# Causal attention: value matmuls cut at the PSUM bank instead of in equal shares

### Which function is being tuned?

```python
q = rope((x @ Wqa @ Wqb).reshape(b, s, 16, 16))
k, v = ...                                   # 4 key heads, each repeated for 4 query heads
scores = einsum('bqhd,bkhd->bhqk', q, k) * scale
scores = where(causal, -inf, scores)         # keys later than the query
w = softmax(scores)
out = einsum('bhqk,bkhd->bqhd', w, v).reshape(b, s, 256)
x = x + out @ Wout + bout
```

### What does the change do?

The causal value pieces were equal shares of the queries in units of 128, one for each score unit of the next block; a share that crossed column 512 was cut there. After, each piece runs to the end of its PSUM bank (column 512 or 1024). Blocks 0 to 3 have two pieces, the others one; with four units the pieces go with units 0 and 2, with two units with 0 and 1 (block 3) or 0 alone (block 4), and the other units have none. The last block's piece and the first attention are as before. `plan` is computed from the new steps.

```diff
+def causal_piece(j, share, shares):
+
+    banks = cut([], P * j, N)
+    turns = [shares * n // len(banks) for n in range(len(banks))]
+    return banks[turns.index(share)] if share in turns else None
...
         for u, (j, heads, _) in enumerate(todo_s):
             of_block = through[j] - (through[j - 1] if j > 0 else 0)
             share = u - (through[j] - of_block)
-            lo = P * (j - 1) if causal else 0
-            at = [lo + (N - lo) // P * part // of_block * P for part in (share, share + 1)]
+            if causal:
+                piece = causal_piece(j - 1, share, of_block) if j > 0 else None
+                steps.append((u, j - 1, *piece) if piece else (u, None, 0, 0))
+                continue
+            at = [N // P * part // of_block * P for part in (share, share + 1)]
             steps.append((u, j - 1, *at) if j > 0 else (u, None, 0, 0))
```

### Where does the old version spend its time?

One profiled execution on the slowest core, in us unless ns is written; L12 is line 12 of the kernel. 1 busy time (PEld: TensorE's weight loads), 2 busy tenths in 40 slices (PEclk: granted clock), 3 DMA queues, 4 the chain that ended last, 5 costly groups with the idle time before them and its releaser, 6 DMA issues. The chain is left out here.

```text
span 1218.7 us, 17905 instructions; the slowest of 8 cores (1184.5 to 1218.7 us)
## 1 busy us (share of the span) xinstructions
PE 940.9 (77%) x6828; PEld 391.0 (32%) x6828; DVE 889.1 (73%) x1645; ACT 507.3 (42%) x539; POOL 397.4 (33%) x439
## 2 busy tenths in 40 slices
PE   5815066998989898888899774767699999998743
PEld 3412022333333333333333232533233333332332
DVE  5602279997979899898999446874778887874187
ACT  1501201544545445445455651222046666656411
POOL 3101312645646455545644542012001111111220
PEclk9967587998989989899999896875689999998866
DMA  7998982418162332517121223014522322301121
GB/s 155 115 157 125 233 108 36 74 37 117 37 101 54 69 51 59 95 37 118 37 63 36 83 61 113 35 52 98 121 40 49 49 50 50 49 17 50 58 72 70
DMA packets 84634, 92.41 MB, mean 76 GB/s; under 512 B 28872, under 2 KB 55832, under 8 KB 84324
## 3 DMA queue, kind: packets, MB, share of 16 engines
q1 hardware_dynamic: 79786, 85.53, 38.0%
q10 hardware_dynamic: 4266, 5.47, 1.6%
q0 software_dynamic: 496, 0.26, 0.1%
HBM read 64.10 MB, written 25.96 MB: 74 GB/s over the span
## 5 line engine op out<-in xcount | busy, mean ns | idle before, releaser
L1133 ACT ACTIVATE Aprob<-Asc 128x1024 f32<-128x1024 f32 x256 | 261.6, 1025 | 294.1 <-DVE Asc L1192 293.0
L1145 DVE TENSOR_REDUCE Amx<-Amp 128x1 f32<-128x512 f32 x464 | 306.7, 682 | 44.0 <-PE Amp L1286 36.5
L1081 POOL TENSOR_TENSOR Anear<-Agates,tabs 128x484 f32<-128x484 f32 (+2 forms) x256 | 240.1, 940 | 231.2 <-DVE Asc L1192 203.8
L1280 PE MATMUL Amp<-AKA,AQA 99*128 99x512 bf16 (+5 forms) x636 | 187.7, 340 | 63.2 <-DMA AKA<-rows 35.0
L1145 DVE TENSOR_REDUCE Cmx<-Cmp 128x1 f32<-128x512 f32 (+3 forms) x276 | 174.6, 661 | 42.6 <-PE Cmp L1274 24.4
L1133 ACT ACTIVATE Cprob<-Csc 128x1024 f32<-128x1024 f32 (+4 forms) x176 | 150.0, 872 | 120.6 <-PE Csc L1242 120.2
L1192 DVE TENSOR_TENSOR Asc<-Asc,Anear 128x484 f32<-128x484 f32 (+2 forms) x256 | 154.0, 602 | 44.0 <-PE Asc L1250 29.4
L1321 PE MATMUL Aop<-Aprob,AVA 128*32 128x256 f32 x2048 | 168.5, 404 | 8.9 <-ACT Aprob L1133 8.3
L1250 PE MATMUL Asc<-AQA,AKA 99*128 99x512 bf16 (+9 forms) x704 | 160.3, 332 | 7.3 <-ACT Aprob L1133 6.7
L1280 PEld LDWEIGHTS Amp<-AKA,AQA 99*128 99x128 bf16 (+1 forms) x636 | 53.3, 99 | 213.0 <-DVE Amx L1145 100.6
L1057 POOL TENSOR_SCALAR_AFFINE_SELECT Cprob<-Cprob 128x512 f32<-128x512 f32 x64 | 40.6, 634 | 248.0 <-ACT Cprob L1133 248.0
(11 more groups left out here) (215 smaller groups left out, 926.9 us busy)
## 6 DMA issues: line engine op xcount, KB each, us to landing
Agates<-gate SPq DMA_DIRECT2D x16, 1024.0 KB, 8.2
AQA<-q SPq DMA_DIRECT2D x48, 128.0 KB
AKA<-k SPq DMA_DIRECT2D x42, 128.0 KB
CQA<-q SPq DMA_DIRECT2D x36, 128.0 KB
v<-vt SPq DMA_DIRECT2D x2, 2048.0 KB, 30.4
AVA<-v SPq DMA_DIRECT2D x8, 512.0 KB, 14.6
o<-group_out SPq DMA_DIRECT2D x64, 64.0 KB, 2.1
item<-o SPq DMA_DIRECT2D x4, 1024.0 KB, 5.2
```

The source lines that it names most:

```text
L1081: pool.tensor_tensor(near[:, u % 2, 0:hi - lo], gates[:, g, lo:hi], tabs[:, hg * G + g, place], ALU.mult).then_inc(s_prod, 1)
L1133: act.activation(prob[:, j % 2, heads[0]:heads[-1] + 1, lo:], score_view(u, heads, lo), ACT.Exp).then_inc(s_exp, 1)
L1145: vec.reduce_max(mx[:, lo // BANK, heads[0]:heads[-1] + 1, i], max_bank(n, u)[:, 0:len(heads) * (hi - lo)].rearrange("p (g c) -> p g c", g ...
L1280: x = pe.matmul(bank[:, base + c0:base + c1], rows[0:rowcount], KA[hg][0:rowcount, g, c0:c1], start=(c0 == lo), stop=True, skip_group_chec ...
```

### What were the times without the change?

| | |
|---|---|
| median of three runs | 1208.22 us (1207.23 to 1223.27) |
| span of the profiled execution (core 3, the slowest) | 1218.7 us |
| busy in that span: TensorE, VectorE, ScalarE, GpSimd | 940.9, 889.1, 507.3, 397.4 us |
| value matmuls of the causal stage (L1321, `Cop`) | 95.0 us, 1344 records |
| their weight loads | 27.8 us, 1344 records |
| causal score matmuls (L1242, `CQA`,`CKA`) | 70.2 us, 288 records |
| maxima of the causal stage on VectorE (L1145, `Cmp`) | 174.6 us, 276 records |

### What was expected?

The prediction took TensorE to bound the causal stage. 12.8 us of new waiting less 8.4 us saved from fewer value runs gave about 4 us slower: 1212 us, range 1198 to 1227, with 0.91 chance of within 2%.

### What happened to the run time?

The kernel now needs 1.3% more time.

| | before | after |
|---|---|---|
| median, us (lowest to highest) | 1215.74 (1207.23 to 1241.63) | 1227.38 (1219.0 to 1240.68) |
| ratio after / before, 95% interval | | 1.0133 (1.0081 to 1.0185) |
| span of the profiled execution, us | 1218.7 (core 3) | 1228.9 (core 4) |
| causal stage, us, median of eight cores | 250.35 (250.2 to 251.2) | 267.8 (267.4 to 268.0) |

The kernel is slower by 1.3%. Executions of either kernel differ by over 1%, so the ratio leaves disturbed ones out; the stage is the sharper measure. Its median is 17.45 us longer, and every core has 16.3 to 17.7 us of it. As 1.33% of 1208 us is 16 us, no loss outside the stage can be told.

A forecast was written before the change was run, and what follows sets the result against it.

The forecast's parts named there:

- TensorE sets the pace in the stage: Causal stage: TensorE busy 48.15 of 50 us, so its time taken out counts unless a new wait takes its place.
- The lost cover: First value piece at blocks 1, 2, 3 and 5: 0.4 us new waiting each, 1.6 us per group, 12.8 us in all.
- Seven fewer runs of value matmuls: Causal value matmuls: 12 runs per group instead of 19, each saving 0.15 us fixed cost, 8.4 us over eight groups.
- the strongest way to be slower by over 2%: Three maxima in one step make TensorE wait on VectorE, 0.7 us at four boundaries per group: 22 us more, 1234 us; chance 0.06.
- One more maximum unit: At block boundaries that lost cover: one more maximum unit, placed by step weight, fills perhaps 0.2 us.

### Why was the prediction right in its direction and short in its size?

The prediction was 1212 us, 4 us slower, with 1227 us as the upper end; measured were 1227.38 us and a ratio of 1.0133 (1.0081 to 1.0185). The direction was right. The causal stage, on each core the time from the first causal value matmul to the start of the last copy of `op`, went from 250.35 to 267.8 us, 17.45 us longer.

The main cause is the wait of each key block's first value piece for its exponentials and GpSimd's mask, which the change left uncovered in two ways: by its position and by the maxima that moved with it. With the mask left out of both kernels the change cost 3.95 us of the stage in place of 17.45 us. With the same bank pieces one step later, and the maxima placed anew by the same rule, the stage took 249.3 us. With the maxima placed as before in both, that one step took it from 256.3 to 245.35 us.

The sum was 12.8 us of new waiting less 8.4 us saved. On core 0 TensorE's idle time in the stage rose by 21.1 us (16.2 to 37.3) and its busy time fell by 3.7 us. The steps one by one:

- *TensorE sets the pace in the stage, so what is taken out there counts.* Right before (48.15 of 50 us busy), but the change itself ended it: 43.48 of 50 us after.
- *The lost cover costs 0.4 us at blocks 1, 2, 3 and 5, 12.8 us in all.* The mechanism holds. The rows of one group show waits for the mask of 0.2 to 0.5 us at blocks 1, 2, 3, 5 and also 7, where the kernel before has none, and the listed wait for the mask grew by 11.7 us (11.4 to 23.1). That this is so near 12.8 us is in part luck: with the change's pieces and the maxima placed as before, the mask wait rose by 4.3 us only (to 15.7). The rest came with the bunched maxima, which this term did not count. The Trainium skill, "TensorE: Matmul & The Clock Gate", Part 2, says that matmuls stay in program order. The trace agrees: behind the value piece that waited 0.53 us and started at 960.86, the maximum queued after it starts at 961.21.
- *Seven fewer runs of value matmuls save 8.4 us.* The size of one run was right: 512 queries take 0.99 us from the first start to the next operation's (942.37 to 943.36), which is what 0.15 us and 0.21 us per 128 queries give. But in the change TensorE's busy time fell by 3.7 us on core 0 and by 5.9 us on core 3, where the clock was the same as before. Where the mask wait was made small (2.4 us, with pieces one step later and maxima as before), it fell by 7.3 us on core 4, and 3.5 us of that went into new idle time. So the saving is there, but little of it in the change, and at its best about 4 us of the stage.
- *The bunched maxima are only the strongest way to be slower by over 2%, 22 us on top.* This is the step that failed: in the sum they stood at nothing. They were no remote case but a sure part of it, because the plan places maxima by the weight of a step, and the change made the weights uneven: three units and one by turns. With the change's pieces and the maxima as before, the stage took 256.3 us: the bunching is worth 11.5 us, half of the 22 us. Nor is it waiting on VectorE alone: between these two kernels the waits for VectorE fell from 11.1 to 5.1 us, and the wait for the mask from 23.1 to 15.7 us. The bunching took one maximum unit out of the steps ahead of each of blocks 3, 5 and 7 (two are left of three), where they had covered the mask: one group's mask waits there are 0.53, 0.49 and 0.27 us with bunched maxima, and none with the old placement.
- *One more maximum unit fills perhaps 0.2 us of the gap.* Wrong in direction: between a block's last scores and its first value piece the number of units stayed at three for blocks 1 and 2 and fell to two for blocks 3 and 5. The extra unit of a bunched step stands behind the value piece, where it covers nothing of that chain.

The two costs do not add up singly: the pieces without the bunching cost 6.0 us, the bunching without the pieces 5.9 us, both together 17.45 us. Our reading is that each takes away cover that the other then lacks; the rows show it at blocks 3, 5 and 7. What stays open is why 12.0 us of VectorE waits appear with late pieces and the old placement of the maxima. In the code the maximum units use two PSUM banks by turns, and each waits until VectorE has read the one two before it; a kernel with more banks for them was not tried.

### What carries over to other kernels?

Work that looks like filler on the busiest engine may be what covers a chain on the others: before merging pieces, find the chain that the engine will wait for at the next boundary (here 2.4 us of scores, exponential and mask) and count what is left to run meanwhile. When pieces get longer, put them after that chain rather than right at its end; the same pieces, with the maxima placed by the same rule, took 267.8 us in units 0 and 2 and 249.3 us in units 1 and 3. And where a schedule is computed from the weights of steps, a change of the steps changes the schedule too: compare both halves by themselves.

### What was not expected of the hardware?

The fixed cost of a run of value matmuls goes with the run, not with the number of pieces in it. In the timeline of TensorE of the kernel before, a run with a cut in it, sixteen records of 128 queries:

```profile
977.73 0.66 PE L1321 MATMUL Cop<-Cprob,CVA 128*32 128x128 f32 x16
978.33 0.39 PE L1271 MATMUL Cmp<-CKA,CQA 99*128 99x512 bf16 x1
```

It takes 0.60 us from its start to the next operation's; eight records of 256 queries took 0.57 us. A cut inside a run costs 0.03 us, a run of its own 0.15 us. The Trainium skill, "TensorEngine Tiling (Array Packing)", Key Properties, says that a change of the tiling mode drains TensorE. These numbers agree with it, as the value matmuls use tiles of 128x32 and nearly all their neighbours 99 or 128 rows by 128 columns; that the drain is what costs the 0.15 us was not shown, as the runs differ from their neighbours in data type too.

The granted clock did not suffer from the new waits: 1.00, the upper of its two levels, with TensorE busy for 43.48 of 50 us. Only in the last group, which has no maxima, did it fall: on core 0, after a stretch with TensorE busy for 43.86 of 50 us (1050 to 1100), to a mean of 0.64 over the first 17 us, in which TensorE was busy for 14.08 us, and back to 1.00 after. In the kernel before it fell there too, to a mean of 0.79 over 16.2 us. Five of the eight cores had a mean of 0.97 over the whole stage and three 0.99, and the stage of the five was only 0.3 to 0.6 us longer.
